# Stores, scratch copy, row-tiled Gram and a two-tile tower in a recommendation kernel

### Which function is being tuned?

```python
conv1 = einsum('bid,bjd,ijk->bkd', e, e, W1.reshape(39, 39, 128))
hidden1, final1 = conv1[:, :64], conv1[:, 64:]
conv2 = einsum('bid,bjd,ijk->bkd', e, hidden1, W2.reshape(39, 64, 128))
z = sum(concatenate([final1, conv2], axis=1), axis=2)          # 2048 x 192
h = concatenate([z, dense_ctx], axis=1)                        # 2048 x 208
h = maximum(h @ W_top1 + b_top1, 0)                            # 512
h = maximum(h @ W_top2 + b_top2, 0)                            # 256
y = h @ W_top3                                                 # 1
```

### Which lines change?

- The scratch of a tile becomes one array of 59 rows x 4 quarters, and a load takes a quarter's columns of it. The arrays stay four.
- The gathered rows are stored in two parts, fields 0 to 19 and 20 to 38, four stores each (before: 26 and 13 fields, with the 20 wrapped rows stored a second time from SBUF, twelve stores). One copy inside DRAM makes the 20 wrapped rows. The first part is stored ahead of the third quarter's loads, the copy and the second part ahead of the fourth's.
- The Gram step uses two row tiles of 64 rows (two sample groups each): 16 matmuls of 80 columns for a quarter instead of 8 of 160, into two banks, in two steps instead of three; ScalarE copies 320 elements at a time, from both banks.
- top1, top2 and y are done once for two tiles, with 256 columns; z stays once a tile. The steps are spread over three quarters.
- The hidden layer is transposed after the third chunk instead of the fourth, and ScalarE holds the next factor ahead of the first Gram copies.

```diff
...
 PADDED = 2 * HALF_F
-GCOLS = 2 * GROUPS * HALF_F
-GRAM_BLOCKS = (3, 3, 2)
+SIDES = 2
+SGROUPS = GROUPS // SIDES
+GCOLS = 2 * SGROUPS * HALF_F
+GRAM_STEPS = 2
+GBLOCKS = QBLOCKS // GRAM_STEPS
...
 M1, M2 = TOP1 // 128, TOP2 // 128
+PAIR = 2
+WIDE = PAIR * TILE
+MBANK = BANK // WIDE
...
 XROWS = FIELDS + max(max(o) for o in OFFSETS)
-PARTS = ((0, 26), (26, 13))
-STORES = (((0, 0, 26), (FIELDS, 0, XROWS - FIELDS)), ((26, 26, 13),))
-STORED = 16 * sum(len(s) for s in STORES)
+WRAPPED = XROWS - FIELDS
+PARTS = ((0, WRAPPED), (WRAPPED, FIELDS - WRAPPED))
+STORED = 16 * QUARTERS
...
 LOAD_ORDER = (1, 2, 0, 3)
-STORE_AHEAD = 3
+STORE_AT = (2, 3)
...
 LEAD = 1
-HIDDEN_TURN_AT = 3
-GRAM_AT = {3: (0, 1), 5: (2,)}
-TOP2_AT = 4
+HIDDEN_TURN_AT = 2
+TOWER_AT = {(1, 2): "z", (2, 1): "top1", (3, 1): "top2", (3, 2): "y"}
+GRAM_AT = {3: 0, 6: 1}
...
     return SHIFTED + FIELDS if c == REST else ROWS[0]
-def ends_tile(n):
-    return n // QUARTERS - 1 if n % QUARTERS == 1 and n > 1 else None
+def tower_step(n, c):
+    tile, q = divmod(n - QUARTERS, QUARTERS)
+    step = TOWER_AT.get((q, c))
+    if tile < 0 or step != "z" and tile % PAIR == 0:
+        return None, None
+    return step, tile
+def half_of_pair(r):
+    return slice(r % PAIR * TILE, (r % PAIR + 1) * TILE)
...
         x_rows = [sb(f"x_rows{p}", [TILE, FIELDS * DIM]) for p in range(2)]
-        x_fields = [nc.dram_tensor(f"x_fields{t}", (QUARTERS, XROWS, QCOLS), F32, kind="Internal").ap()
+        x_fields = [nc.dram_tensor(f"x_fields{t}", (XROWS, QUARTERS * QCOLS), F32, kind="Internal").ap()
...
         hx = [sb(f"hx{p}", [128, BLOCKS, 2 * HID]) for p in range(2)]
-        x_diag = sb("x_diag", [128, BLOCKS, 2, GROUPS, HALF_F])
+        x_diag = sb("x_diag", [128, BLOCKS, SGROUPS, 2, HALF_F])
...
             .rearrange("r (c k) -> r c k", k=HID)
-        z1_ctx = sb("z1_ctx", [HID + CTX, TILE])
+        z1_ctx = sb("z1_ctx", [HID + CTX, WIDE])
         z1_odd = sb("z1_odd", [HID, TILE])
-        z2 = sb("z2", [128, TILE])
-        top1 = sb("top1", [128, M1, TILE])
-        top2 = sb("top2", [128, M2, TILE])
-        y_sb = sb("y_sb", [1, TILE])
+        z2 = sb("z2", [128, WIDE])
+        top1 = sb("top1", [128, M1, WIDE])
+        top2 = sb("top2", [128, M2, WIDE])
+        y_sb = sb("y_sb", [1, WIDE])
...
         hidden_ps = [pb(f"hidden_ps{s}", [128, BANK]) for s in range(2)]
-        aux_ps = [pb(f"aux_ps{s}", [128, BANK]) for s in range(2)]
+        aux_both = pb("aux_ps", [128, SIDES, BANK])
+        aux_ps = [aux_both[:, s, :] for s in range(SIDES)]
...
         gathered = [[sem(f"gathered{p}_part{k}") for k in range(len(PARTS))] for p in range(2)]
-        stored = [[sem(f"x_stored{p}_{q}") for q in range(QUARTERS)] for p in range(2)]
+        stored = [[sem(f"x_stored{p}_part{k}") for k in range(len(PARTS))] for p in range(2)]
+        wrapped = [sem(f"x_wrapped{p}") for p in range(2)]
...
                 sp.dma_start(ids_sb[t % 2][:], ids[t * TILE:(t + 1) * TILE, :]).then_inc(ids_loaded[t % 2], 16)
-            def store_x(t):
-                for k, (_, fields) in enumerate(PARTS):
-                    sp.wait_ge(gathered[t % 2][k], 16 * fields * (t // 2 + 1))
-                    for q in range(QUARTERS):
-                        rows = x_rows[t % 2][q::QUARTERS, :].rearrange("b (f d) -> b f d", d=DIM)
-                        to = x_fields[t][q, :, :].rearrange("f (b d) -> b f d", d=DIM)
-                        for row, f, n in STORES[k]:
-                            sp.dma_start(to[:, row:row + n, :], rows[:, f:f + n, :]).then_inc(stored[t % 2][q], 16)
+            def store_x(t, k):
+                f, fields = PARTS[k]
+                sp.wait_ge(gathered[t % 2][k], 16 * fields * (t // 2 + 1))
+                for q in range(QUARTERS):
+                    rows = x_rows[t % 2][q::QUARTERS, f * DIM:(f + fields) * DIM].rearrange("b (f d) -> b f d", d=DIM)
+                    to = x_fields[t][f:f + fields, q * QCOLS:(q + 1) * QCOLS].rearrange("f (b d) -> b f d", d=DIM)
+                    sp.dma_start(to, rows).then_inc(stored[t % 2][k], 16)
+            def wrap_x(t):
+                sp.wait_ge(stored[t % 2][0], STORED * (t // 2 + 1))
+                sp.dma_start(x_fields[t][FIELDS:XROWS, :].rearrange("f (q c) -> (f q) c", q=QUARTERS),
+                             x_fields[t][0:WRAPPED, :].rearrange("f (q c) -> (f q) c", q=QUARTERS))\
+                  .then_inc(wrapped[t % 2], 16)
...
                 n = t * QUARTERS + q
-                sp.wait_ge(stored[t % 2][q], STORED * (t // 2 + 1))
+                if q == 0:
+                    sp.wait_ge(stored[t % 2][1], STORED * (t // 2 + 1))
+                    sp.wait_ge(wrapped[t % 2], 16 * (t // 2 + 1))
...
                         sp.dma_start(pairs[n % SETS][m][s * FIELDS:(s + 1) * FIELDS, :],
-                                     x_fields[t][q, offset:offset + FIELDS, :])\
+                                     x_fields[t][offset:offset + FIELDS, q * QCOLS:(q + 1) * QCOLS])\
...
                 sp.dma_start(dst, src).then_inc(consts, 16)
-            store_x(0)
+            store_x(0, 0)
+            wrap_x(0)
+            store_x(0, 1)
...
                 for q in range(QUARTERS):
-                    if q == STORE_AHEAD and t + 1 < TILES:
-                        store_x(t + 1)
+                    if q == STORE_AT[0] and t + 1 < TILES:
+                        store_x(t + 1, 0)
+                    if q == STORE_AT[1] and t + 1 < TILES:
+                        wrap_x(t + 1)
+                        store_x(t + 1, 1)
...
                     load_arrays(t, q)
-            sp.wait_ge(y_stored, 16 * TILES)
+            sp.wait_ge(y_stored, 16 * TILES // PAIR)
...
                 return aux_ps[(AUX[use] - 1) % 2]
-            def take_gram(n, b):
-                bank = aux_bank(("gram", n, b))
-                t, q = divmod(n, QUARTERS)
-                blocks, l0 = GRAM_BLOCKS[b], sum(GRAM_BLOCKS[:b])
-                view = bank[:, 0:blocks * GCOLS].rearrange("p (l a g f) -> p a f l g", a=2, g=GROUPS, f=HALF_F)
-                col = (q * QBLOCKS + l0) * GROUPS
+            def take_gram(n, s):
+                act.wait_ge(aux_ready, AUX["gram", n, s])
+                q = n % QUARTERS
+                cols = slice((q * GRAM_STEPS + s) * GBLOCKS * GROUPS, (q * GRAM_STEPS + s + 1) * GBLOCKS * GROUPS)
+                view = aux_both[:, :, 0:GBLOCKS * GCOLS].rearrange("p r (x a f) -> p a f r x", a=2, f=HALF_F)
...
                     for a in range(2):
-                        last = copy(to[HID * a:HID * (a + 1), :, col:col + blocks * GROUPS]
-                                    .rearrange("p f (l g) -> p f l g", g=GROUPS), view[rows:rows + HID, a, :, :, :])
-                last.then_inc(aux_copied, 1)
+                        last = copy(to[HID * a:HID * (a + 1), :, cols].rearrange("p f (r x) -> p f r x", r=SIDES),
+                                    view[rows:rows + HID, a, :, :, :])
+                last.then_inc(aux_copied, SIDES)
...
                 bank = aux_bank(("z1", r))
-                copy(z1_ctx[0:HID, :], bank[0:HID, 0:TILE])
+                copy(z1_ctx[0:HID, half_of_pair(r)], bank[0:HID, 0:TILE])
...
                 bank = aux_bank(("z2", r))
-                copy(z2[:], bank[:, 0:TILE]).then_inc(aux_copied, 1)
+                copy(z2[:, half_of_pair(r)], bank[:, 0:TILE]).then_inc(aux_copied, 1)
             def relu(out, bank, bias, ms):
-                for m in range(ms):
-                    last = nc.scalar.activation(out[:, m, :], bank[:, m * TILE:(m + 1) * TILE],
+                for k, m in enumerate(ms):
+                    last = nc.scalar.activation(out[:, m, :], bank[:, k * WIDE:(k + 1) * WIDE],
...
             def take_top1(r):
-                relu(top1, aux_bank(("top1", r)), bias1, M1)
+                for k in range(M1 // MBANK):
+                    relu(top1, aux_bank(("top1", r, k)), bias1, range(k * MBANK, (k + 1) * MBANK))
                 if r + 1 < TILES:
-                    load_ctx(r + 1)
+                    load_ctx((r + 1) // PAIR)
             def take_top2(r):
-                relu(top2, aux_bank(("top2", r)), bias2, M2)
+                relu(top2, aux_bank(("top2", r)), bias2, range(M2))
             def take_y(r):
-                if r:
-                    act.wait_ge(y_stored, 16 * r)
+                pair = r // PAIR
+                if pair:
+                    act.wait_ge(y_stored, 16 * pair)
                 bank = aux_bank(("y", r))
-                copy(y_sb[:], bank[0:1, 0:TILE]).then_inc(aux_copied, 1)
+                copy(y_sb[:], bank[0:1, 0:WIDE]).then_inc(aux_copied, 1)
                 act.wait_ge(aux_copied, AUX["y", r])
-                act.dma_start(y[:, r * TILE:(r + 1) * TILE], y_sb[:]).then_inc(y_stored, 16)
+                act.dma_start(y[:, pair * WIDE:(pair + 1) * WIDE], y_sb[:]).then_inc(y_stored, 16)
...
                 t, q = divmod(n, QUARTERS)
-                r = ends_tile(n)
...
```

(129 more changed lines are left out.)

### What does the profiler show before the change?

One profiled execution on the slowest core, in us unless ns is written; L12 is line 12 of the kernel. 1 busy time (PEld: TensorE's weight loads), 2 busy tenths in 40 slices (PEclk: granted clock), 3 DMA queues, 4 the chain that ended last, 5 costly groups with the idle time before them and its releaser, 6 DMA issues. The chain is left out here.

```text
span 967.1 us, 24542 instructions
## 1 busy us (share of the span) xinstructions
PE 792.0 (82%) x10048; PEld 553.9 (57%) x10048; DVE 687.0 (71%) x614; ACT 598.8 (62%) x1250; POOL 589.3 (61%) x628
## 2 busy tenths in 40 slices
PE   0025379889898989898998989898998989899896
PEld 0012157566575757566665757575665757575665
DVE  3048196886969695978968595978869696969640
ACT  0013275777758576667777576757777576768573
POOL 6777777777777777576767657576767667000000
PEclk9997779999999999999998999999999999999999
DMA  4366678877778777688687868788687877766400
GB/s 151 44 152 154 141 174 178 192 160 199 145 196 184 175 188 161 162 179 196 140 212 148 190 159 169 170 171 204 136 203 159 187 178 174 192 149 174 114 1 1
DMA packets 188531, 153.82 MB, mean 159 GB/s; under 512 B 147002, under 2 KB 158004, under 8 KB 188292
## 3 DMA queue, kind: packets, MB, share of 16 engines
q1 hardware_dynamic: 167908, 141.86, 60.8%
q0 software_dynamic: 19968, 10.26, 7.8%
q10 hardware_dynamic: 544, 0.14, 0.1%
HBM read 136.70 MB, written 15.47 MB: 157 GB/s over the span
## 5 line engine op out<-in xcount | busy, mean ns | idle before, releaser
L240 POOL DMA_INDIRECT x_rows<-in_tbl,ids_sb x624 | 589.1, 944 | 235.2 <-issue 187.5
L280 DVE TENSOR_TENSOR array<-held_ps,array 117x1024 f32<-117x1024 f32 x256 | 299.2, 1207 | 6.3 <-issue 0.4
L280 DVE TENSOR_TENSOR pairs<-held_ps,array 117x1024 f32<-117x1024 f32 x128 | 156.0, 1218 | 190.6 <-DMA array<-x_fields 121.7
L322 ACT ACTIVATE held_ps<-array 117x1024 f32<-117x1024 f32 x192 | 195.7, 1020 | 151.5 <-DMA array<-x_fields 83.5
L457 PE MATMUL hidden_ps<-array,w_pair 117*32 117x256 f32 x4096 | 272.7, 392 | 0.0
L457 PE MATMUL hidden_ps<-pairs,w_pair 117*32 117x256 f32 (+1 forms) x3072 | 202.8, 387 | 70.7 <-DVE pairs L280 67.6
L472 PE MATMUL aux_ps<-x_diag,hx 128*128 128x160 f32 x1024 | 190.3, 334 | 82.5 <-DVE hx L288 81.4
L472 PEld LDWEIGHTS aux_ps<-x_diag,hx 128*128 128x128 f32 x1024 | 157.7, 207 | 137.7 <-DVE hx L288 99.7
L322 ACT ACTIVATE gram_h<-aux_ps 64x240 f32<-64x240 f32 (+1 forms) x384 | 130.8, 341 | 77.9 <-PE aux_ps L472 72.3
L457 PEld LDWEIGHTS hidden_ps<-pairs,w_pair 117*32 117x32 f32 (+1 forms) x3072 | 102.8, 111 | 132.6 <-issue 68.1
L457 PEld LDWEIGHTS hidden_ps<-array,w_pair 117*32 117x32 f32 x4096 | 123.4, 112 | 93.4 <-issue 29.1
(11 more groups left out here) (23 smaller groups left out, 200.0 us busy)
## 6 DMA issues: line engine op xcount, KB each, us to landing
array<-x_fields SPq DMA_DIRECT2D x768, 156.0 KB
x_rows<-in_tbl,ids_sb POOLq DMA_INDIRECT x624
x_fields<-x_rows SPq DMA_DIRECT2D x64, 104.0 KB
x_fields<-x_rows SPq DMA_DIRECT2D x64, 80.0 KB
x_fields<-x_rows SPq DMA_DIRECT2D x64, 52.0 KB
w_second<-in_w_pairs SPq DMA_DIRECT2D x1, 1280.0 KB
w_final<-in_w_final SPq DMA_DIRECT2D x1, 640.0 KB
wt<-in_w_top SPq DMA_DIRECT2D x1, 512.0 KB
```

What stands on the lines that cost most here:

```text
L240: pool.indirect_dma_start(out=x_rows[p][:, f * DIM:(f + 1) * DIM], out_offset=None, in_=tables[f], in_offset=bass.IndirectOffsetOnAxis(ap= ...
L280: nc.vector.tensor_tensor(bufs[into][0:rows, :], factor[0:rows, :], bufs[sbuf_m][0:rows, :], ALU.mult).then_inc(products, 1)
L322: return nc.scalar.activation(out, in_, ACT.Copy)
```

### How long did it take before?

| what | us |
|---|---|
| median of 3 runs | 959.17 (957.01 to 960.79) |
| the profiled execution, its own time | 969.28 |
| span of its profile | 967.1 |
| PE (TensorE matmul) busy | 792.0 (82%) |
| DVE (VectorE) busy | 687.0 (71%) |
| ACT (ScalarE) busy | 598.8 (62%) |
| POOL (GpSimd) busy | 589.3 (61%) |
| sync queue's transfers, share of 16 DMA engines | 60.8% |
| DMA packets, bytes | 188531, 153.82 MB |

### What was predicted before the run?

TensorE and the sync queue's order were taken to bound the loop together, with GpSimd next. A tile falling from 54.2 to likely 50 us saves 4.2 us, over fifteen tiles 63 us: 959 becomes 896 us, range 870 to 940.

### Did it help?

Run time went down by 4.8%.

The kernel after took 914.62 us (median; before in the same comparison 959.58 us), a ratio of 0.9522 with a 95% interval of 0.9484 to 0.9559: 4.8% faster, 45 us. The predicted time was 896 us with a range of 870 to 940 us. The mean granted TensorE clock was 0.958 of full speed in the profiled execution before and 0.955 after, so the gain does not come from the clock.

A forecast was written before the change was run, and what follows sets the result against it.

The forecast's parts named there:

- Most of VectorE's wait behind the twelve stores goes, and the tile shrinks from 54.2 to 50 us with it: Sync queue and VectorE: most of the 11.54 us wait was expected to go, the tile ending between 48.5 and 52 us.
- the one stop of 11.54 us: VectorE's wait for an array, after twelve stores held the sync queue 12.46 us ahead of the last quarter's loads.
- The upper layers for two tiles save only starts, perhaps 1 us a tile: Upper layers done for two tiles: column count unchanged, only starts saved, perhaps 1 us a tile.
- Eight stores in two groups instead of twelve in one block free the queue: Sync queue: eight stores and one copy, a quarter's loads between groups, 39 instead of 59 scattered rows; most waiting goes.
- No gain from the Gram step in row tiles: Gram step on TensorE: paired matmuls might save about 1.2 us a quarter, but doubled weight loads can eat it.
- the 0.153 us: Gram step on TensorE: time taken for each matmul, from twelve taking 1.83 us before the change.
- The strongest other way: Gram step: doubled matmuls each keep 0.153 us, a tile pays 9.8 us, kernel near 1000 us; slower given 0.11.
- TensorE alone needs 47 us a tile, GpSimd 48.5 us, so the tile ends at about 50: Tile loop: TensorE about 47 us, GpSimd's 39 gathers with gaps 48.5 us; tile between 48.5 and 52 us.
- Fifteen tiles at 4.2 us are 63 us: Whole kernel: 4.2 us less in each of fifteen tiles, 63 us in all, from 959 to about 896 us.
- The 54.2 us at the start of the sum: Tile loop before the change: one tile's time, from one block of stores to the next.

### Why was the prediction right in direction and range, and too large in size?

The main cause of the 45 us: in each tile VectorE stood still at one place for two things, an array that the sync queue issued behind a block of stores, and a factor that ScalarE copied only behind the tower's steps. The change shortens both: that stop took 8.6 to 11.5 us in each of the tiles 1 to 14 before, and after it 9.1 and 7.7 us in the first two and 2.6 to 5.3 us in the rest. With the transfers changed alone the kernel took 957.0 us, with all the rest changed alone 953.8 us, with both 914.6 us; with the transfers and only the order of the tower and the factor changed, and no engine's work made less, 919.4 us (before: 960 us).

- **Most of VectorE's wait behind the twelve stores goes, and the tile shrinks from 54.2 to 50 us with it.** This step failed. The wait for loads did go when the transfers were changed alone (89.6 to 5.2 us between 128 and 780 us), but the wait for the factor took its place (36.6 to 110.4 us) and the gain was 4 us in all. In the kernel after, 54.5 us of wait for loads are left. The prediction read the one stop of 11.54 us as a wait for the queue only. Another tile's stop in the same trace, 8.62 us, is put down to ScalarE's factor, and in a stop of 9.35 us that is put down to a load the factor had come only 0.8 us earlier; had I compared them, the second wait would have been seen. That the whole change gained nonetheless is luck as far as this step goes: it also moved the factor ahead of work on ScalarE, which the forecast did not count. The Trainium skill, in "Perfetto Trace Analysis", section "Tensor Engine Instruction (MATMUL, LD_WEIGHTS)", states that ScalarE, VectorE and GpSimd run strictly in order and only TensorE may pull weight loads ahead; the trace agrees: with the transfers changed alone, ScalarE copied the factor at 485.98 us, only after it had waited 3.90 us for z and 3.57 us for top1.
- **The upper layers for two tiles save only starts, perhaps 1 us a tile.** This was counted as TensorE time, and the spreading of the tower and the earlier factor were given no term at all. It is that order on TensorE and ScalarE which, with the transfers changed, took the kernel from 957.0 to 919.4 us; no run has the work for two tiles by itself.
- **Eight stores in two groups instead of twelve in one block free the queue.** Both halves of this count, but only once the order on ScalarE is changed too. With twelve stores of the old layout in one block, and all the rest changed, the kernel took 953.8 us; with the eight of the new layout in one block 935.8 us; with the eight in two groups 914.6 us. A tile's stores held the queue 11.8 us before and 10.4 us after on the mean. Two groups alone, with the twelve old stores and the old order, made the kernel slower (998.9 us).
- **No gain from the Gram step in row tiles.** Mis-sized, though by little. The trace counts two MATMUL instructions for each float32 matmul of the program (in the kernel after, 2048 for the 1024 of the Gram step), and the 0.153 us were for one instruction. Half a quarter's step in row tiles is sixteen such instructions with their weight loads and takes 1.05 us, 0.066 us each, where the same half step on 128 rows is eight and takes 1.28 us; a quarter saves 0.46 us, 1.8 us a tile if all of it counted. Undoing it alone in the kernel after gave 927.9 us, so it is worth 13 us there, 0.9 us a tile, against 128 rows in the same two steps. Against the old form (128 rows, three steps) the row tiles with their two steps, the two-tile tower and the earlier transpose are together worth 5 us (919.4 against 914.6 us), and the intervals of these two overlap. The strongest other way, twice as many instructions at 0.153 us each, did not come about.
- **TensorE alone needs 47 us a tile, GpSimd 48.5 us, so the tile ends at about 50.** The pace came out at 49.5 us, and GpSimd's gathers with their gaps take (589.2 + 189.9) / 16 = 48.7 us. But GpSimd limits only the first tiles. Between 128 and 780 us it never waited for another engine, and the sync queue waited 18.7 us for gathers, 16.3 us of it up to 232 us, where VectorE's two longest stops are; the last gather ended at 782.1 us, 39 us before the last tile's transpose at 821.06 us. TensorE was busy 608.3 of those 652 us, 46.2 us a tile (596.9 us before, 49.0 us a tile), and VectorE still waits 6.7 us a tile, partly for loads that wait for TensorE. So the number was met, but the later tiles did not wait for GpSimd; its 48.7 us would leave a faster loop less than 1 us a tile.
- **Fifteen tiles at 4.2 us are 63 us.** The two profiled executions give nearly that size per tile, 4.1 us, on partly wrong grounds. But 63 us came from 15 tiles where 14 gained, and the end got 2.8 us longer: 14 x 4.1 - 2.8 = 54.6 us, about the difference of the two profiled spans (967.1 and 912.4 us). The profiled execution of before was itself 10 us longer than its median, and the medians differ by 45 us, about 3.4 us a tile. The 54.2 us at the start of the sum were one tile's; the mean in the same trace was 53.6 us.

### What carries over to other kernels?

When an instruction waits for two things, the profile names only the later one; removing it pays no more than the time by which it came after the other, here 0.8 us in a stop of 9.35 us, and 0.4% of the kernel's time where most of the named waits were removed. Look at the same stop in several tiles: if the name of the releaser changes from one to the next, two waits lie on top of each other, and only a change to both is worth making. In an engine that works in order, put the operation that another engine needs soonest ahead of those that themselves wait.

### What did the runs show of the hardware?

- **Row tiles and weight loads.** A MATMUL instruction of 64 rows and 80 columns, with its own load of 128 weight columns, took 0.066 us in a row of sixteen over two row tiles (1.05 us for 16). On all 128 rows, with 160 columns, one took 0.160 us in a row of eight (1.28 us). The Trainium skill, "TensorE: Matmul & The Clock Gate", section "LDWEIGHTS (loading the stationary operand)", gives a load P / 1.2 ns for P columns, whatever the rows: by an estimate from that page 107 ns for 128 columns, so loads one after the other would need 1.7 us for 16. The measurement is well under that. It agrees with "TensorEngine Tiling (Array Packing)", section "Key Properties", also of the Trainium skill, by which different tiles can load and multiply in parallel.
- **Stores of 128-byte pieces hold the queue that issues them.** Four stores of 76 or 80 KB held the sync queue 2.9 to 8.0 us in the kernel after, and twelve of 52 to 104 KB 10.1 to 12.9 us in the kernel before. Twelve loads of 156 KB in 4 KB rows took 6.12 us between two groups of four stores of 6.71 and 6.58 us.
- **The same twelve stores, moved on the queue in part, cost 3 to 4%.** With eight of them a quarter earlier the kernel before took 998.9 us against 960.9 us (ratio 1.0366, 1.0294 to 1.0438); why stays open.
